# A two-layer graph network: layer 0 of a two-layer row is signalled on its own last product, and partial two-layer visits are read out one chunk sooner

### What is the reference?

```python
# layer 0
adj_hat = adj + eye
d = 1 / sqrt(sum(adj_hat, axis=1))
x = layernorm(x + relu((adj_hat * d[:, None] * d[None, :]) @ (x @ W) + b))
# layer 1
support = x @ weight
o = relu(support + adj @ support + x @ self_weight)
x = layernorm(x + pair_norm(o))      # pair_norm: mean over all rows, one scale
```

### What was edited?

TensorE counts a new semaphore, `l0_closed`, on the last layer-0 product of a two-layer visit, which is followed by the visit's last six products of layer 1. `sum_row` and `add_visit_up` of a two-layer visit wait for that count instead of the whole last slice. `add_visit_up` of a partial two-layer visit (D alone) moves from behind the split of the second chunk after its visit to behind the first. Visits of layer 0 alone keep the old wait and the old place.

```diff
@@ Visit
     added: bool = False
+    closed: int = -1
     out: int = -1
@@ planning of the sets
-    rows_done = 0
+    rows_done = duals = 0
     for v in visits:
         v.done = rows_done
         if v.layers == (L0, L1):
+            duals += 1
+            v.closed = duals
             v.sets = {L0: 0, L1: 1}
@@ vector
+            def wait_l0(v):
+
+                if L1 in v.layers:
+                    dve.wait_ge(l0_closed, v.closed)
+                else:
+                    dve.wait_ge(slice_multiplied, v.end)
+
             def add_visit_up(v):
-                dve.wait_ge(slice_multiplied, v.end)
+                wait_l0(v)
...
             def sum_row(v):
                 m = ORDER[v.row]
-                dve.wait_ge(slice_multiplied, v.end)
+                wait_l0(v)
...
                 split_lo(chunk)
+                v = ended(n, 0)
+                if v is not None and visits[v].layers == (L0, L1) and not visits[v].final:
+                    add_visit_up(visits[v])
                 v = ended(n, 1)
-                if v is not None and L0 in visits[v].layers and not visits[v].final:
+                if v is not None and visits[v].layers == (L0,) and not visits[v].final:
                     add_visit_up(visits[v])
@@ tensor, multiply, behind the six products of layer l
+                        if end and chunk.layers == (L0, L1) and l == L0:
+                            last.then_inc(l0_closed, 1)
```

More of the change, by code:

```diff
@@ L376, in graph_kernel @@
         x_in = [sem(f"x_in{k}") for k in range(NB)]
+        l0_closed = sem("l0_closed")
         l0_read = sem("l0_read")
```

### Where does the old version spend its time?

One profiled execution on the slowest core, in us unless ns is written; L12 is line 12 of the kernel. 1 busy time (PEld: TensorE's weight loads), 2 busy tenths in 40 slices (PEclk: granted clock), 3 DMA queues, 4 the chain that ended last, 5 costly groups with the idle time before them and its releaser, 6 DMA issues.

```text
span 1903.1 us, 20444 instructions
## 1 busy us (share of the span) xinstructions
PE 1732.4 (91%) x7682; PEld 1407.5 (74%) x7682; DVE 1454.5 (76%) x1898; ACT 1209.3 (64%) x1644; POOL 21.5 (1%) x34
## 2 busy tenths in 40 slices
PE   1099999999999999978999999999989999999983
PEld 0077778888887888767787788788868888877862
DVE  4486687686878679975777575575589999999987
ACT  3576686676856646654554554454468888888865
POOL 0000000000000000100000000000000000000001
PEclk7599999999999999999999999999999999999995
DMA  9999999999899568753444545545579999999943
GB/s 399 421 421 420 421 371 421 420 364 416 332 399 370 217 274 352 273 183 123 164 174 169 184 162 196 184 170 199 194 298 393 386 387 386 386 368 374 386 174 88
DMA packets 80291, 572.02 MB, mean 301 GB/s; under 512 B 8961, under 2 KB 8961, under 8 KB 12097
## 3 DMA queue, kind: packets, MB, share of 16 engines
q1 hardware_dynamic: 76608, 557.88, 74.9%
q0 software_dynamic: 3584, 12.85, 2.2%
HBM read 566.49 MB, written 4.19 MB: 300 GB/s over the span
## 4 chain that ended last, share of the span: by engine, by line
PE 75%; DVE 11%; DMA 9%; ACT 3%; issue 1%; SPq 0%; POOL 0%; ACTq 0%; DVEq 0%
PE acc L982 18%; PE acc L984 18%; PE acc L988 18%; DVE lo L687 6%; DMA s<-in_adjN 4%; PE pD L964 4%; PE pC L964 4%; DMA zr<-in_adjT 2%; DMA raw<-in_adjT 2%; ACT hi L514 1%; PE pA L982 1%; PE pA L984 1%; PE pA L988 1%; PE pB L982 1%; PE pB L988 1%
## 5 line engine op out<-in xcount | busy, mean ns | idle before, releaser
L982 PE MATMUL acc<-hi,rhi 128*128 128x512 f32 x1792 | 719.0, 401 | 44.3 <-DVE lo L687 26.5
L984 PE MATMUL acc<-lo,rhi 128*128 128x512 f32 x1792 | 702.1, 392 | 0.0
L687 DVE TENSOR_TENSOR lo<-raw,hi 128x1024 fp32r<-128x1024 f32 x528 | 627.4, 1220 | 77.1 <-ACT hi L514 73.1
L514 ACT ACTIVATE hi<-raw 128x1024 fp32r<-128x1024 f32 x528 | 544.3, 1055 | 168.5 <-PE pD L964 78.9
L988 PE MATMUL acc<-hi,rlo 128*128 128x512 f32 x1792 | 556.2, 392 | 0.0
L982 PEld LDWEIGHTS acc<-hi,rhi 128*128 128x128 f32 x1792 | 338.9, 189 | 135.3 <-DVE lo L687 42.6
L984 PEld LDWEIGHTS acc<-lo,rhi 128*128 128x128 f32 x1792 | 338.8, 189 | 73.1 <-issue 5.0
L988 PEld LDWEIGHTS acc<-hi,rlo 128*128 128x128 f32 x1792 | 338.5, 189 | 72.3
L687 DVE TENSOR_TENSOR lo<-zr,hi 128x1024 fp32r<-128x1024 f32 x188 | 225.3, 1222 | 43.6 <-ACT hi L514 40.7
L514 ACT ACTIVATE hi<-zr 128x1024 fp32r<-128x1024 f32 x188 | 197.2, 1059 | 53.5 <-PE acc L988 16.9
L686 DVE TENSOR_TENSOR rlo<-zr,rhi 128x256 fp32r<-128x256 f32 x123 | 52.1, 423 | 176.7 <-ACT hi L514 176.6
(11 more groups left out here) (164 smaller groups left out, 1526.8 us busy)
## 6 DMA issues: line engine op xcount, KB each, us to landing
raw<-in_adjT SPq DMA_DIRECT2D x264, 1024.0 KB, 5.5
zr<-in_adjT SPq DMA_DIRECT2D x94, 1024.0 KB, 6.2
raw<-in_adjN SPq DMA_DIRECT2D x54, 1024.0 KB, 17.6
o<-in_adjT SPq DMA_DIRECT2D x32, 1024.0 KB, 10.5
s<-in_adjN SPq DMA_DIRECT2D x30, 1024.0 KB, 18.9
s<-in_adjT SPq DMA_DIRECT2D x30, 1024.0 KB, 14.7
zr<-in_adjN SPq DMA_DIRECT2D x28, 1024.0 KB, 19.5
s<-in_xT POOLq DMA_DIRECT2D x8, 512.0 KB, 8.0
```

Of the source, the lines that this page charges most:

```text
L514: S.activation(hi[n % DEEP][:, :], slice_of(chunk, j), ACT.Copy).then_inc(hi_ready, 1)
L687: V.tensor_sub(lo[n % DEEP][:, :], slice_of(chunk, j), hi[n % DEEP][:, :].bitcast(f32)).then_inc(slice_split, 1)
L982: T.matmul(banks[h][:, :], a, hi[n % DEEP][:, part], start=opens, stop=False, skip_group_check=True)
L984: T.matmul(banks[h][:, :], a, lo[n % DEEP][:, part], start=False, stop=False, skip_group_check=True)
```

### What were the times without the change?

| | |
|---|---|
| median of three runs | 1904.98 us (1902.94 to 1906.03) |
| the profiled execution | 1904.95 us, of which its span is 1903.1 us |
| PE busy | 1732.4 us (91% of the span) |
| DVE busy | 1454.5 us (76%) |
| ACT busy | 1209.3 us (64%) |
| chain that ended last | PE 75%, DVE 11%, DMA 9%, ACT 3% |
| granted TensorE clock, mean | 0.961 of full speed |

### What was expected?

TensorE was taken to set the pace in phases 2 and 3, so only its standing time could be won. 1904.95 - 5.4 - 2.9 - 0.9 = 1895.75, or 1895.8 us; range 1891.4 to 1899.0.

### What happened to the run time?

New time over old: 0.9957, so close to no change.

The changed kernel takes 1895.55 us in the median of six runs (1895.49 to 1898.57), beside 1904.51 us for the kernel before in the same rounds (1902.94 to 1906.03, six runs): a ratio of 0.9957, 95% interval 0.9944 to 0.9970. That is 9.0 us or 0.43% faster; the prediction was 1895.8.

The account below looks back on a forecast made before the run.

Parts of the forecast that it names:

- D to E: Phase 2, partial visit D to visit E: TensorE's wait behind the adds into `ux` goes, gain 5.4 us.
- The ends of E to I: Ends of phase 2's visits E to I: `t` starts sooner by VectorE's idle time and overlap, 2.9 us together.
- the first rival: Visit ends: adds lie wholly beside layer 1's products, 7.3 us instead of 2.9, total 1891.4; chance 0.06.
- J: End of visit J, opening of phase 3: 1.3 us won locally, lost in a longer `lo` wait; counted 0, bound 1.3.
- New counts and reads beside products: Seven more TensorE counts, and VectorE reading set 0 while set 1 is written: cost 0, bound 1.1 us.
- The clock: TensorE behind D: 3.3 us at half speed, 1.7 lost against 2.6 before, so 0.9 us won.
- the cover for the moved adds: Inside E: the split pushed back 1.2 us by the moved adds still comes in time, with 1.3 us to spare.
- the slow rival: Behind D or at 1396.05: long half-speed stretch, slower once over 29 us, 1933 at the longest; chance 0.04.

Follow-up runs that it names:

- The moved adds alone: Kernel before with only D's adds moved ahead of row 6's second half, every wait the old one: 1897.03 us, ratio 0.9964; run again 1898.73 us.
- the signal alone: Kernel before with the new count and its waits, D's adds left behind the split of E's second chunk: 1902.22 us, ratio 0.9986.
- the two kernels on one chip: Changed kernel and kernel before with only D's adds moved, both unchanged, rerun together: 1895.72 and 1898.73 us.
- The adds between the splits: Changed kernel with `sum_row` of a two-layer visit put between the splits of the next chunk's two slices: 1891.30 us, ratio 0.9933.
- J's copy one chunk later: Changed kernel with only ScalarE's copy of J's set 1 moved one chunk later: 1892.52 us, ratio 0.9935.
- the changed kernel's other one: Second profiled execution of the changed kernel, nothing altered, from the rerun beside the kernel with only D's adds moved: 1897.06 us.

### Why was the prediction right, and where a step was off?

- **D to E** (5.4 us): right, 5.5. What was late next was the transpose behind the norm, as forecast, and no wait for `lo` stands inside E. The moved adds alone and the signal alone show that the place did it; the signal is worth something at D (0.7 us) only once the wait for the norm is out of the way.
- **The ends of E to I** (2.9 us): right, 7.3 - 4.4 = 2.9 by the waits, 3.0 by the two kernels on one chip. The adds between the splits show that the split in front was the limit: with it out of the way the waits fell to 0.12 us each. So the first rival, adds wholly beside the products, failed for the reason given and not because they can't be.
- **J** (0): right in sum. The wait for `lo` grew by 0.62 us, not by 1.3 to 4.3; another 0.51 came back as a new wait ahead of it. The prediction took for one wait what became two. J's copy one chunk later shows that its reason held: the `hi` behind that copy took the gain.
- **New counts and reads beside products** (0): right. The products beside the adds keep their step of 0.225 us.
- **The clock** (0.9 us won): this step missed in the execution shown under the result, and came in the changed kernel's other one. It assumed 3.3 us at half speed behind D, 1.7 lost, against 2.6 lost before. In the execution shown there is none behind D. From E's opening to F's it was 890.38 - 860.32 = 30.06 us and is 883.76 - 856.51 = 27.25; 0.36 of the 2.81 is the shorter wait, so 2.45 was won there, near the bound of 2.6. But D's last pair starts 1.69 us later than before (852.91 against 851.22), at the stretch from 816.8 to 820.0, which isn't the change's. Together 0.8, the forecast sum by chance. In the other execution the stretch stands behind D, and E to F takes 28.88 us: 30.06 - 28.88 - 0.36 = 0.8 won, at the place and of the size that was forecast. So the mechanism (equal waits, mostly but not always followed by a stretch at half) held, and a single value for one execution was more than it could give. The Trainium skill, TensorE: Matmul & The Clock Gate, section "What's actually happening", has the monitor run freely through the kernel's time; the runs agree: 2.57 us of wait at one place, with a stretch at half speed in one execution of the changed kernel and without in another.
- **Accounting** between the two profiled spans: +1.69 to D's end, -5.50 to E's opening, -2.45 and -0.36 in E and at its end, -2.54 from F's opening to the long wait of phase 3, together -9.16 (1386.89 against 1396.05); the spans differ by 9.3.
- **The rivals**: the cover for the moved adds held, as E's third slice found its `lo`; in the changed kernel's two profiled executions the clock was at half for some 3.3 us at phase 3's opening, and behind D for as long in one and not at all in the other, far from the 29 us that the slow rival needed.

### What carries over to other kernels?

A signal given earlier is worth only the time for which its receiver already stood idle; read the receiver's idle time before the instruction, not the sender's lead (1.36 us of lead gave 0.36 and 0.73). When an engine works in order, moving an instruction in its queue can be worth more than signalling it (5.5 against 2.9 us here), and the best place for the read-out was where the signal fell, between two pieces of the work that is queued there. The Trainium skill, Perfetto Trace Analysis, section "Matmuls", has read-outs overlap the next products by turning over the banks; in these runs the banks were apart, and the overlap came only once the reader's queue was free at that moment (1.11 us of wait against 0.12). Before counting a gain at the border of two stages, follow what releases the next stage's first inputs: J's 1.3 us were lost to a copy in another engine's queue.

### What did the runs show of the hardware?

A stretch at half clock costs nothing where TensorE would have waited anyway. The longest shows it best: before, the 78.3 us from 26.0 to 104.3 ran at half speed, with TensorE busy for 12.43 us; in the changed kernel's execution the same stretch ran at full speed.

```profile
26.00:104.30 78.30, 12.40 (x46) 10.97 (x47) 38.81 (x29) 42.00 (x75) 0.55 (x1) 1.00 1.01 422
```

At 783 us the two are still only 0.13 us apart (783.38 and 783.51). This stretch makes nearly the whole difference between the mean granted clocks, 0.961 before and 0.983 after, so that difference says nothing of the time that was won.

Before, TensorE ran at half speed from 800.8 to 804.1, the changed kernel didn't, yet at 811 both are at the same point; the changed kernel waits longer on the way, 0.73 us for the norm at 804.77 and 1.32 instead of 0.77 us for `lo` at 811 (first before, then after):

```profile
811.13 0.50 PE L982 MATMUL acc<-hi,rhi 128*128 128x512 f32 x1 [0.77 <-DVE lo L687]
...
816.08 0.66 PE L1024 MATMUL pC<-ident,ux 128*128 128x128 f32 x4 [1.91 <-ACT ux L558]
```

```profile
804.77 0.65 PE L1040 MATMUL pC<-ident,ux 128*128 128x128 f32 x4 [0.73 <-ACT ux L562]
...
811.26 0.50 PE L996 MATMUL acc<-hi,rhi 128*128 128x512 f32 x1 [1.32 <-DVE lo L691]
...
816.21 0.69 PE L1040 MATMUL pC<-ident,ux 128*128 128x128 f32 x4 [1.89 <-ACT ux L562]
...
828.92 0.47 PE L996 MATMUL acc<-hi,rhi 128*128 128x512 f32 x1 [3.23 <-DVE t L785]
```

Behind the next wait, of 1.9 us in both, the clock fell in the changed kernel (816.8) and not before. There nothing covers it: 0.13 us apart at 811 and 816, the two are 828.92 - 827.21 = 1.71 apart at D's opening, some 1.6 us lost. In all the traces of this case D opens either at 827.2 to 827.5 us (five) or at 828.9 to 829.4 us (six), though nothing ahead of it was changed in any of them, and the changed kernel's two executions fall one on each side. That runs of one program, and the medians of one program on two occasions (1897.03 and 1898.73 us for the moved adds alone), differ by steps of some 1.6 us fits this. So a difference of 3 us was only to be trusted from one chip and several rounds.
